# Beginning of a gated graph network: half rows of the adjacency first, aggregated into both chunks, and one adjacency sum moved

**Trace summary.** How to read it: one execution, slowest core, us unless ns; L and a number is a source line. 1 busy time by engine, 2 the same in 40 slices (tenths; PEclk the granted TensorE clock), 3 DMA queues, 4 the chain that set the end, 5 groups by cost and what they waited for, 6 DMA issues and landing times.

```text
span 1125.4 us, 14505 instructions
## 1 busy us (share of the span) xinstructions
PE 1104.8 (98%) x5001; PEld 916.9 (81%) x5001; DVE 951.8 (85%) x1301; ACT 629.4 (56%) x1051; POOL 84.0 (7%) x119
## 2 busy tenths in 40 slices
PE   9998999999999999999999999999999999999995
PEld 8986888888788888888878888888878888888884
DVE  6997888988768888898787898988978789888877
ACT  6654575664444756656434566566544465665732
POOL 1002000000303000000030200000011300000005
PEclk9998999999999999999999999999999999999998
DMA  9573646537566465275654852744756557446552
GB/s 305 201 259 115 186 150 188 182 120 218 197 216 216 166 203 175 92 248 189 201 183 148 281 170 93 239 153 132 241 171 189 210 181 223 155 146 187 161 177 75
DMA packets 114365, 206.53 MB, mean 184 GB/s; under 512 B 10214, under 2 KB 28144, under 8 KB 113648
## 3 DMA queue, kind: packets, MB, share of 16 engines
q1 hardware_dynamic: 111376, 195.86, 54.6%
q0 software_dynamic: 2640, 9.44, 2.3%
q10 hardware_dynamic: 272, 0.26, 0.1%
HBM read 156.77 MB, written 16.25 MB: 154 GB/s over the span
## 4 chain that ended last, share of the span: by engine, by line
PE 90%; DVE 7%; issue 1%; ACT 1%; POOL 1%; DMA 1%; SPq 0%; POOLq 0%; DVEq 0%; ACTq 0%
PE slot L658 37%; PE slot L675 20%; PE slot L648 12%; PE slot L689 7%; PE slot L847 6%; PE slot L925 4%; PE slot L714 2%; DVE stats L1466 1%; DVE node_tiles L1318 1%; DVE x_res L1321 1%; DMA h_nodes<-in_adj_dram 1%; DVE agg L1318 1%; DVE adj_ops L1318 0%; DVE adj_sums L1318 0%; PE slot L730 0%
## 5 line engine op out<-in xcount | busy, mean ns | idle before, releaser
L658 PE MATMUL slot<-adj_ops,node_tiles 128*128 128x512 f32 x1380 | 320.6, 389 | 0.0
L658 PEld LDWEIGHTS slot<-adj_ops,node_tiles 128*128 128x128 f32 x1380 | 258.9, 188 | 54.2 <-DVE held L1321 0.4
L658 PE MATMUL slot<-adj_sums,node_tiles 128*128 128x512 f32 x552 | 128.9, 389 | 0.0
L658 PEld LDWEIGHTS slot<-adj_sums,node_tiles 128*128 128x128 f32 x552 | 103.6, 188 | 21.5
L977 ACT ACTIVATE node_tiles<-held 128x512 fp32r<-128x512 f32 x92 | 55.9, 627 | 70.7 <-PE slot L658 36.6
L977 ACT ACTIVATE held<-slot 128x512 f32<-128x512 f32 x69 | 41.3, 599 | 82.2 <-DVE node_tiles L1318 47.3
L689 PE MATMUL slot<-node_tiles,u3T_hi 128*128 128x512 f32 x256 | 86.7, 389 | 0.1
L1070 ACT ACTIVATE rbuf<-slot,bias 128x512 f32<-128x512 f32 x96 | 61.0, 686 | 45.6 <-PE slot L847 27.8
L847 PE MATMUL slot<-agg,u5T_hi 128*128 128x512 f32 x240 | 78.5, 391 | 1.9 <-DVE agg L1318 1.9
L675 PE MATMUL slot<-adj_ops,weight_sums 128*128 128x512 f32 x288 | 79.6, 394 | 0.1
L565 POOL TENSOR_TENSOR rstd<-var_eps,minus_half 128x8 f32<-128x8 f32 (+1 forms) x8 | 14.3, 1783 | 877.5 <-DVE var_eps L1485 877.4
(11 more groups left out here) (198 smaller groups left out, 2258.7 us busy)
## 6 DMA issues: line engine op xcount, KB each, us to landing
adj_ops<-saved_A SPq DMA_DIRECT2D x45, 2048.0 KB, 10.0
adj_ops<-saved_S SPq DMA_DIRECT2D x32, 1024.0 KB, 6.0
h_nodes<-rbuf SPq DMA_DIRECT2D x368, 64.0 KB, 5.2
x_in<-in_x_dram SPq DMA_DIRECT2D x7, 1024.0 KB, 7.3
hT<-x_res SPq DMA_DIRECT2D x112, 64.0 KB, 2.0
x_res<-in_x_dram SPq DMA_DIRECT2D x7, 1024.0 KB, 5.7
out_dram<-x_res POOLq DMA_DIRECT2D x7, 1024.0 KB, 10.2
saved_A<-adj_ops SPq DMA_DIRECT2D x2, 2048.0 KB, 14.5
```

What stands on the lines that cost most here:

```text
L658: last = nc.tensor.matmul(ps, node[:, low, cols], mov[:, k, :], start=not adds and k == n == 0, stop=k == KC - 1 and n == 2, skip_group_ch ...
```

**Old kernel.**

- median of 3 runs: 1127.41 us (1127.31 to 1127.68)
- profiled execution: time, span: 1127.23 us, 1125.4 us
- PE, DVE, ACT busy: 98%, 85%, 56% of the span
- chain that ended last: PE 90%, DVE 7%

**Computes.**

```python
# adj: 1024x1024 (in_mat = out_mat), x: 8x1024x256 seen as 8 graphs
# (adj and x as drawn by setup_inputs), D = 256, T = 3 steps
h = x
for _ in range(3):
    a = einsum('nm,bmd->bnd', adj, h)
    av = concatenate([a, a], -1)
    z = sigmoid(lin(av, w3) + lin(h, u3))
    r = sigmoid(lin(av, w4) + lin(h, u3))
    hv = tanh(lin(av, w5) + lin(r * h, u5))
    h = (1 - z) * h + z * hv
out = layernorm(x + h)      # over the last axis, eps 1e-5
```

**Change tried.** Of rows 0 to 3 the left halves (node tiles 0 to 3) are loaded first, then tiles 0 to 3 of x, then the right halves and the other tiles of x. The left halves are turned, warming transposes follow, and the products of tiles 0 to 3 into both chunks come before those of tiles 4 to 7. All adjacency halves are turned through four single banks of PSUM in rotation. The first half of `half_A(0, 1)` comes before the turning of the weights. All whole copies are made by ScalarE; VectorE's sums for row 0 go. VectorE's subtraction for S4 moves behind the low parts of h.

```diff
             for j in range(KC):
-                load_adj(j)
-            x_0 = nat(x, 0)
+                sp.dma_start(adj_row[j][:, 0:CH], adj[j * P:(j + 1) * P, 0:CH]).then_inc(s_adj[j], DMA)
             sp.dma_start(x_in[:, 0:KC, :], x_0[:, 0:KC, :]).then_inc(s_x_half, DMA)
+            for j in range(KC):
+                sp.dma_start(adj_row[j][:, CH:N], adj[j * P:(j + 1) * P, CH:N]).then_inc(s_adj_right[j], DMA)
             sp.dma_start(x_in[:, KC:KT, :], x_0[:, KC:KT, :]).then_inc(s_xin, DMA)
...
+            def adj_turn(j, h):
+                pe.wait_ge(s_adj_right[j] if j < KC and h else s_adj[j], DMA)
+                if unit(j, h) >= 4:
+                    pe.wait_ge(s_adj_f, unit(j, h) - 3)
+                for k in range(KC):
+                    turned_ = nc.tensor.transpose(turned_in(j, h)[:, k * P:(k + 1) * P],
+                                                  adj_row[j][:, (h * KC + k) * P:(h * KC + k + 1) * P], ident[:])
+                turned_.then_inc(s_adjT, 1)
...
             for j in range(KC):
-                adj_turn(j)
-            pe.wait_ge(s_adj_lo, 2)
+                adj_turn(j, 0)
             wake_clock(26)
...
             def first_aggregate():
+                pe.wait_ge(s_adj_lo, KC)
+                for h in range(2):
+                    pe.wait_ge(s_nat_lo, h + 1)
+                    half_A(0, 0, range(2 * h, 2 * h + 2))
+                for j in range(KC):
+                    adj_turn(j, 1)
+                half_A(1, 0, range(KC))
+                for j in (KC, KC + 1):
+                    for h in range(2):
+                        adj_turn(j, h)
                 pe.wait_ge(s_adj_lo, 2 * KC)
-                pe.wait_ge(s_nat_lo, 1)
-                half_A(0, 0, range(KC))
-                adj_turn(4)
-                adj_turn(5)
-                pe.wait_ge(s_nat_lo, 2)
+                pe.wait_ge(s_nat_lo, 3)
                 half_A(0, 0, range(KC, KT))
-                adj_turn(6)
-                adj_turn(7)
-                half_A(1, 0)
+                for j in (KC + 2, KC + 3):
+                    for h in range(2):
+                        adj_turn(j, h)
+                half_A(1, 0, range(KC, KT))
                 pe.wait_ge(s_adj_lo, 2 * KT)
+                half_A(0, 1, range(KC))
                 weights_first()
-                half_A(0, 1).then_inc(s_A, 1)
+                half_A(0, 1, range(KC, KT)).then_inc(s_A, 1)
                 weights_last()
                 half_A(1, 1).then_inc(s_A, 1)
...
             for j in range(KC):
-                adj_hi(j)
-            first_nodes_hi(0, s_x_half)
-            first_nodes_hi(1, s_xin)
-            adj_whole(2)
-            adj_whole(3)
-            adj_whole(1)
-            for j in range(KC, KT):
-                adj_hi(j)
-                if j % 2:
-                    adj_whole(j - 1)
-                    adj_whole(j)
+                adj_hi(j, 0)
+            act.wait_ge(s_x_half, DMA)
+            first_nodes_hi(range(0, 2))
+            first_nodes_hi(range(2, KC))
+            for j in range(KC):
+                adj_whole(j, 0)
+            for j in range(KC):
+                adj_hi(j, 1)
+            act.wait_ge(s_xin, DMA)
+            first_nodes_hi(range(KC, KT))
+            for j in range(KC):
+                adj_whole(j, 1)
+            for j in range(KC, KT, 2):
+                for copies in (adj_hi, adj_whole):
+                    for h in range(4):
+                        copies(j + h // 2, h % 2)
...
             for j in range(KC):
-                adj_lo(j)
-            first_nodes_lo(0)
-            first_nodes_lo(1)
+                adj_lo(j, 0)
+            first_nodes_lo(1, range(0, 2))
+            first_nodes_lo(2, range(2, KC))
+            for j in range(KC):
+                adj_lo(j, 1)
+            first_nodes_lo(3, range(KC, KT))
             blocks_of_x(0, rbuf[:])
             blocks_of_x(1, rbuf[:])
             for j in range(KC, KT):
-                adj_lo(j)
-                if j == KC + 1:
-                    row0_whole()
+                for h in range(2):
+                    adj_lo(j, h)
...
                     sub(S2_f, S1_f, A11_f).then_inc(s_S_f, 1)
-                    dve.wait_ge(s_S_f, 3)
-                    sub(S4_f, A12_f, S2_f).then_inc(s_S_f, 1)
                     h_lo(0)
                     C_lo(1, 0, slot[1][:, 0, :])
                     C_lo(1, 1, slot[1][:, 1, :])
                     h_lo(1)
+                    dve.wait_ge(s_S_f, 3)
+                    sub(S4_f, A12_f, S2_f).then_inc(s_S_f, 1)
                     dve.wait_ge(s_S_hi, 1)
                     lo(home(S3, 1), S3_f, home(S3, 0)).then_inc(s_S_lo, 1)
```

More of the change, by code:

```diff
@@ L176, in gnn_program @@
         s_adj = [sem(f"adj_row_loaded{j}") for j in range(KT)]
+        s_adj_right = [sem(f"adj_row_right_half_loaded{j}") for j in range(KC)]
         s_w = sem("weights_loaded")
@@ L210, in gnn_program @@
         s_adj_f = sem("adj_kept_whole")
-        s_row0_f = sem("adj_row0_kept_whole")
         s_S_f = sem("adj_sums_ready")
@@ L375, in splits, with unit, turned_in, first_nodes @@
             return 0 < pos < POS - 1
-        def adj_slot(j):
-            return slot[j] if j < 4 else slot[2 + j % 2]
+        def unit(j, h):
+            return h * KC + j if j < KC else 2 * j + h
+        def turned_in(j, h):
+            b = unit(j, h) % 4
+            return slot[2 + b // 2][:, b % 2, :]
+        def first_nodes(low, ks):
+            K, k = divmod(ks[0], KC)
+            return tiles[:, 2 * K:2 * K + 2, low, :].rearrange("p a (k f) -> p k a f", k=KC)[:, k:k + len(ks)]
         def turned(j, h):
-            return wide(adj_slot(j)).rearrange("p (k r q) -> p k r q", r=Q, q=SQ)[:, h * KC:(h + 1) * KC]
+            return turned_in(j, h).rearrange("p (k r q) -> p k r q", r=Q, q=SQ)
         def first_columns(low, j, h):
@@ L463, in exchange_to_features @@
                                          blocks[r * SQ:(r + 1) * SQ, i, :]).then_inc(s_prep, DMA)
+            x_0 = nat(x, 0)
             for j in range(KC):
-                load_adj(j)
-            x_0 = nat(x, 0)
+                sp.dma_start(adj_row[j][:, 0:CH], adj[j * P:(j + 1) * P, 0:CH]).then_inc(s_adj[j], DMA)
             sp.dma_start(x_in[:, 0:KC, :], x_0[:, 0:KC, :]).then_inc(s_x_half, DMA)
+            for j in range(KC):
+                sp.dma_start(adj_row[j][:, CH:N], adj[j * P:(j + 1) * P, CH:N]).then_inc(s_adj_right[j], DMA)
             sp.dma_start(x_in[:, KC:KT, :], x_0[:, KC:KT, :]).then_inc(s_xin, DMA)
@@ L474, in _ @@
             exchange_to_features(0, rbuf, 0)
-            sp.wait_ge(s_nat_lo, 2)
+            sp.wait_ge(s_nat_lo, 3)
             load_x_in(1)
@@ L746, in _ @@
             for j in range(KC):
-                adj_turn(j)
-            pe.wait_ge(s_adj_lo, 2)
+                adj_turn(j, 0)
             wake_clock(26)
             def weights_first():
-                pe.wait_ge(s_adj_f, 2 * (KT - 1))
+                pe.wait_ge(s_adj_f, 2 * KT)
                 pe.wait_ge(s_w, 5 * DMA)
@@ L985, in normalise, with adj_hi, adj_whole, first_nodes_hi @@
                 row.then_inc(s_out, 1)
[L987 to L1001, removed]
+            def adj_hi(j, h):
+                act.wait_ge(s_adjT, unit(j, h) + 1)
+                copy(first_columns(0, j, h), turned(j, h)).then_inc(s_adj_hi, 1)
+            def adj_whole(j, h):
+                act.wait_ge(s_adj_lo, unit(j, h) + 1)
+                copy(whole_columns(j, h), turned(j, h)).then_inc(s_adj_f, 1)
+            def first_nodes_hi(ks):
+                copy(first_nodes(0, ks),
+                     x_in[:, ks[0]:ks[-1] + 1, :].rearrange("p k (a f) -> p k a f", a=DT)).then_inc(s_nat_hi, 1)
             def weight_hi(s, n, ws):
@@ L1324, in sub, with adj_lo @@
                 return nc.vector.tensor_tensor(dst, one, other, ALU.subtract)
[L1326 to L1329, removed]
+            def adj_lo(j, h):
+                dve.wait_ge(s_adj_hi, unit(j, h) + 1)
+                lo(first_columns(1, j, h), turned(j, h), first_columns(0, j, h)).then_inc(s_adj_lo, 1)
             def by_blocks(t):
@@ L1347, in blocks_of_h, with first_nodes_lo @@
                                     ).then_inc(done, 1)
[L1349 to L1359, removed]
-            for j in range(KC):
-                adj_lo(j)
-            first_nodes_lo(0)
-            first_nodes_lo(1)
+            def first_nodes_lo(n, ks):
+                dve.wait_ge(s_nat_hi, n)
+                lo(first_nodes(1, ks), x_in[:, ks[0]:ks[-1] + 1, :].rearrange("p k (a f) -> p k a f", a=DT),
+                   first_nodes(0, ks)).then_inc(s_nat_lo, 1)
+            for j in range(KC):
+                adj_lo(j, 0)
[4 more added lines that the diff above has]
+            first_nodes_lo(3, range(KC, KT))
             blocks_of_x(0, rbuf[:])
@@ L1401, in weight_lo @@
                 last.then_inc(s_w_lo, 1)
-            dve.wait_ge(s_adj_f, 2 * (KT - 1))
-            dve.wait_ge(s_row0_f, 2)
```

(1 more changed line is left out.)

**Estimate beforehand.** TensorE was taken to set the pace first, then VectorE to the end; 1.5 us gained on TensorE and 0.8 us lost on VectorE nearly cancel at the sums of dz, giving 1127.0 us, range 1125.6 to 1128.4.

**After the run.** Change in run time: +0.25%.

The changed kernel takes 1130.28 us (median of 20 runs, 1129.06 to 1132.04) against 1127.49 us for the kernel before (20 runs, 1126.56 to 1129.48): ratio 1.0025, interval 1.0018 to 1.0031. It is 2.8 us slower. The profiled execution took 1131.29 us, its span is 1129.5 us.

What follows compares the result with a forecast made beforehand.

Steps and rivals of the forecast that it cites:

- VectorE's path decides: After the early stretch: VectorE sets the pace; GpSimd's sums of dz start after its split, so the end follows VectorE.
- the removed sums of row 0: VectorE before the weights: dropping these two adds was said only to lengthen its wait there.
- moving S4: VectorE around h: putting this subtraction behind h was said to change the order of work, not the sum.
- the start of aggregation: TensorE's first aggregation: said to be possible near 9.3 us in place of 12.69, 3.4 us earlier.
- The sixteen turnings of right halves: TensorE: sixteen transposes of right halves, 1.91 us, come after the start of aggregation instead of before it.
- TensorE's net gain: TensorE's side in sum: 1.5 us earlier, less some tenths for waits on ScalarE's whole copies.
- the block of 24 products: TensorE before the weights: 24 aggregation products, 3.11 us, come first, so turning the weights begins about 1.3 us later.
- VectorE's delay: VectorE from the low parts of the weights: 0.8 us late, after its 0.3 us wait and a little more go.
- the gap that was to swallow VectorE's delay: Chain at 75.79 us: 0.83 us, read as VectorE awaiting ScalarE behind an early TensorE, swallowing most of the delay.
- its adverse one: Case that TensorE doesn't feed the gap at 75.79 us: the 0.8 us pass through whole, ending at 1128.2 us.

**Why the prediction was wrong, and what in it was right.**

The forecast was 1127.0 us, with 1128.4 us as its upper bound. The changed kernel took 1130.28 us, 2.8 us more than the kernel before.

**Main cause.** Until about 96 us VectorE decides when the end comes: the products of the second step wait for sums that GpSimd makes once VectorE has delivered, and TensorE idles 4.3 us there, before as after. The change makes TensorE aggregate first and turn later. Rows 4 and 5 of the adjacency are turned 3.3 us later (18.96 us for 15.64) and the weights 3.3 us later (31.07 us for 27.76), and VectorE waits for them: 15.3 us in the first 50 in place of 10.8. In the profiled execution it is 2.76 us late by the low part of S3, and GpSimd starts 2.74 us late. With one block of 24 products put ahead of the turning of the weights in the kernel before, and nothing else changed, the kernel took 1129.46 us against 1127.15 us. With that order undone in the changed kernel, and S4 back in its old place, it still took 1129.86 us: rows 4 to 7 were still turned late, VectorE summed the weights late behind them, and TensorE waited 1.25 us for that.

**A second part, with its cause open.** Near 300, 570 and 840 us VectorE pauses some 0.3 us ahead of a low part that TensorE waits for, and those three waits of TensorE take 3.0 us in place of 1.9. They do so in the changed kernel and in the three variants of it that were run, and neither in the kernel before nor with the one block put ahead of the weights in it. No engine's program differs there, and no run shows why VectorE pauses. The prediction had no term for it.

**Right: VectorE's path decides.** The prediction said that the end follows VectorE through the sums of dz, that the removed sums of row 0 only lengthen a wait, and that moving S4 changes the order and not the sum. With S4 moved back alone the changed kernel took 1130.52 us and the low part of S3 started at 49.33 us for 49.53: the move is neutral. No run put the sums of row 0 back alone.

**Wrong size: the start of aggregation.** It was forecast at 9.3 us, 3.4 us early, because the left halves are only 1 MB, as much as two whole rows. The last of them was turned at 8.15 us, hardly before the fourth whole row in the kernel before:

```profile
8.56 1.09 PE L730 MATMUL slot<-ident,h_nodes 128*128 128x128 f32 x8 [0.23 <-DMA h_nodes<-in_adj_dram]
```

Aggregation started at 11.39 us, 1.30 us early. The estimate took the rate of whole rows for half rows; by 6 us 1.05 MB had come in, where it had been 1.40 MB. The sixteen turnings of right halves that moved behind the start (1.75 us in the chain) ate more than that, so TensorE's net gain, forecast as 1.5 us, was a loss of 0.45 us (1.30 less 1.75). With the block of 24 products (2.88 us) the weights turned 3.3 us later, where 1.3 us was forecast. That 1.3 us was also too small by the prediction's own terms: 3.11 us for the block less 1.5 us is 1.6 us. VectorE's delay became 2.8 us in the profiled execution, where 0.8 us was forecast.

**Wrong step: the gap that was to swallow VectorE's delay.** The chain of waits of the kernel before has a piece "issue" of 0.83 us at 75.79 us. The prediction read it as idle time of VectorE, in which it awaits ScalarE behind an earlier TensorE. The timeline of the same stretch shows VectorE at work in it:

```profile
75.46 1.25 DVE L1345 STREAM_TRANSPOSE rbuf<-hT 128x1024 f32<-128x1024 f32 x1
```

This transposition runs to 76.71 us and covers the piece. The piece is there after the change too, with the same 0.83 us, and between 50 and 106 us VectorE has one wait, as long in both kernels; this is the piece after, and the wait before and after:

```profile
78.54 0.83 issue
```

```profile
DVE agg L1318 <- ACT agg L977: 0.7, 1, 0.7
```

```profile
DVE agg L1337 <- ACT agg L994: 0.7, 1, 0.7
```

That wait is for a copy that ScalarE makes of what VectorE has just written, so it moves with VectorE. There was nothing to swallow the delay, and it passed whole to the sums of dz. This is the case that the prediction had put as its adverse one, at 1128.2 us. With the delay of the profiled execution put in, that case gives 1127.4 + 2.8 = 1130.2 us, close to the median of 1130.28; but this agreement is luck in part, as the profiled execution took 1131.29 us and 1.1 us of it are the later pauses.

**Not weighed: an earlier TensorE is worth nothing alone.** In the changed kernel with the right halves held back until the left ones had landed, aggregation began at 10.53 us, earlier than in any other kernel here, and the kernel took 1131.43 us, longer than any other, because the weights landed later and VectorE waited 3.25 us for them.

**What to carry to other kernels.**

Where one engine's path decides the end, order the work of the others by what feeds that engine: here products that nobody waits for stood ahead of turnings that VectorE waits for, and with one block so moved VectorE was 2.1 us late and the end 2.3 us. Before a gap in the chain of waits is counted as slack, look in the timeline and in that engine's own list of waits whether the engine is idle in it. Two delays ahead of one engine can overlap, and then undoing one of them gives little back. And before a delay found at the start of a trace is called the whole loss, compare the two traces to their ends: here 1.1 us more came after 290 us.

**What was not expected of the hardware.**

Half rows, 128 pieces of 2 KB each, came in more slowly than whole ones, of 4 KB a piece, from 3 us on. Stretches of 1 us from 3 to 5 us (busy us of PE, PEld, DVE, ACT, POOL, granted clock, share of the transfer engines, GB/s), before:

```profile
3.00:4.00 1.00, 1.00 (x7) 1.00 (x6) 0.00 (x0) 0.00 (x0) 1.00 (x3) 1.00 0.85 303
4.00:5.00 1.00, 1.00 (x7) 0.76 (x6) 0.00 (x0) 0.00 (x0) 0.73 (x3) 1.00 1.00 397
```

and after:

```profile
3.00:4.00 1.00, 1.00 (x7) 1.00 (x6) 0.00 (x0) 0.00 (x0) 1.00 (x3) 1.00 0.67 228
4.00:5.00 1.00, 1.00 (x8) 0.94 (x6) 0.00 (x0) 0.00 (x0) 0.73 (x3) 1.00 0.80 210
```

With the right halves issued only once the left ones had landed, the rate from 4 to 6 us was still only 229 and 247 GB/s, so the right halves behind them aren't the main reason. The size of a piece alone isn't it either: x comes in pieces of 1 KB, and from 8 to 9 us of the kernel before, when nothing larger came in, the rate was 382 GB/s:

```profile
8.00:9.00 1.00, 0.77 (x8) 0.53 (x6) 0.95 (x2) 1.00 (x2) 0.00 (x0) 1.00 1.10 382
```

The last left half was turned at 8.15, 8.06 and 8.78 us in three kernels with these loads, and at 7.28 us with the right halves held back. Whether the number of transfers in flight or the tiles of x among them sets the rate was not tried, and the cause stays open.

The Trainium skill, page "DMA: Bandwidth & Descriptors", section "Queues, rings and completion order", says that each transfer engine takes its work in the order of its ring, while transfers needn't complete in the order of issue. It does not explain why the left halves landed late: nothing was ahead of them in the rings, and by the order alone the right halves behind would not hold them up, yet with those held back the last left half was turned 0.9 us earlier, in one execution each. No run here shows the engines one by one.
